# Layer 1: the gate scan in two parts inside two loops, and the layer norm's statistics by groups

### What is the reference?

```python
x = x + jnp.tanh(g_xattn[1]) * _L1_xattn_ref(_layernorm(x, axis=-1), ctx_1024, ctx_1024, ...)

if_in = jnp.concatenate([q, k, v], axis=-1)
ig = jnp.einsum('bsf,hf->bsh', if_in, igate_w) + igate_b
fg = jnp.einsum('bsf,hf->bsh', if_in, fgate_w) + fgate_b
...
log_fg = jax.nn.log_sigmoid(fg)
cs = jnp.cumsum(log_fg, axis=2)
...
log_D = logfg_mat + jnp.swapaxes(ig, -2, -1)
max_log_D = jnp.max(log_D, axis=-1, keepdims=True)
D = jnp.exp(log_D - max_log_D)
qk = jnp.einsum('bhsd,bhtd->bhst', qh, kh / math.sqrt(DH))
C = qk * D
normaliser = jnp.maximum(jnp.abs(jnp.sum(C, axis=-1, keepdims=True)), jnp.exp(-max_log_D))
h = jnp.einsum('bhst,bhtd->bhsd', C / (normaliser + EPS), vh)
```

### What does the change do?

`phase_ln` before layer 1 and `phase_gate_scan` are gone as phases. The norms are done by groups of 8 row chunks on GpSimd: seven groups inside the down projection, the last one, with the statistics of the last tile, at the start of the gate projections. The scan of the first 12 sequences (`FIRST1`) is spread over the last 14 of the 32 steps of the gate projections, and the scan of the other 20 over steps 3 to 10 of the gated memory. The loads of the memory's first sequence are issued inside the gate projections, and the two key loads of a half become one. The loads of two weight matrices in the gate projections come later. The diff, cut to its core:

```diff
+NORM_VALUES, NORM_STEPS, NORM_CHUNKS = (0.5, D / 4.0, 1.0 / D, LN_EPS, -0.5), 10, 8
...
+def group_norms(k, pool, t, g, first):
+    at, b = slice(g * NORM_CHUNKS, (g + 1) * NORM_CHUNKS), (g - first) * NORM_STEPS
...
+    pool.tensor_tensor(diff, st[:, :, 1], st[:, :, 4], ALU.subtract).then_inc(step, 1)
+    pool.tensor_tensor(mean, st[:, :, 1], st[:, :, 4], ALU.add).then_inc(step, 1)
+    pool.tensor_tensor(m2, st[:, :, 2], st[:, :, 5], ALU.add).then_inc(step, 1)
...
+    pool.tensor_tensor(m2, m2, c(LN_EPS), ALU.add).then_inc(step, 1)
+    pool.wait_ge(step, b + 9)
+    pool.tensor_tensor(rstd, m2, c(-0.5), ALU.pow).then_inc(step, 1)
+    pool.wait_ge(step, b + 10)
...
@@ -1521,12 +1567,21 @@
...
                 for s in range(k.NB):
+                    c = s // SEQ
+                    if s % SEQ == 0 and c % GC == 0 and c >= 2 * GC:
+                        g = c // GC - 2
+                        pool.wait_ge(stat_done, NORM_CHUNKS * (g + 1))
+                        group_norms(k, pool, norm, g, 0)
...
                     for c in range(SC):
...
+                for g in range(NT // GC - 2, GROUPS):
+                    pool.wait_ge(stat_done, NORM_CHUNKS * (g + 1))
+                    group_norms(k, pool, norm, g, 0)
             @block.scalar
...
@@ -1584,7 +1639,7 @@
...
-                for c in range(NT + 2):
+                for c in range(NT + 1):
...
@@ -1624,7 +1679,171 @@
...
+FIRST1 = 12
...
+class GateScan:
...
+    def __init__(self, k, ph, name, lo, hi, bi, bf, ps):
...
+        self.rows, self.R, self.bi, self.bf, self.ps = slice(lo * NH1, hi * NH1), (hi - lo) * NH1, bi, bf, ps
...
+    def load(self, sp):
+        for dst, src in ((self.Bi, self.bi), (self.Bf, self.bf)):
+            sp.dma_start(dst[:, :], src[self.rows, :]).then_inc(self.loaded, 16)
+        for at, dst in ((1, self.gf), (3, self.lf), (0, self.gi), (2, self.li)):
+            sp.dma_start(dst[:, :], self.k.gD[self.lo:self.hi, at * NH1:(at + 1) * NH1, :]).then_inc(self.loaded, 16)
+    def store(self, sp):
+        sp.wait_ge(self.a_part, 5)
+        sp.dma_start(self.k.aD[self.rows, :], self.ap[:, :]).then_inc(self.stored, 16)
+        sp.wait_ge(self.m_part, 5)
+        sp.dma_start(self.k.mD[self.rows, :], self.mp[:, :]).then_inc(self.stored, 16)
+    def scalar(self, act, at):
+        s, f, e, cs = self.nc.scalar, self.f, self.e, self.cs
+        if at == 0:
+            act.wait_ge(self.step, 3)
+            s.activation(e[:, :], f[:, :], ACT.Abs).then_inc(self.acts, 1)
+            act.wait_ge(self.acts, 1)
+            s.activation(e[:, :], e[:, :], ACT.Exp, scale=-1.0).then_inc(self.acts, 1)
+        if at == 1:
+            act.wait_ge(self.acts, 2)
+            s.activation(e[:, :], e[:, :], ACT.Ln, bias=1.0).then_inc(self.acts, 1)
+        if at == 2:
+            act.wait_ge(self.step, 8)
+            s.activation(cs[:, :], cs[:, :], ACT.Exp, scale=-1.0).then_inc(self.acts, 1)
+        if at == 3:
+            act.wait_ge(self.turned, 1)
+            s.activation(self.k.floorT[:, :].rearrange("p (c r) -> p c r", c=SC)[:, :, self.rows],
+                         self.ps[:, 0:SC * self.R].rearrange("p (c r) -> p c r", c=SC), ACT.Copy).then_inc(self.floor_ready, 1)
+    def gpsimd_zero(self, pool):
+        pool.memset(self.zero[:, :], 0.0).then_inc(self.zeroed, 1)
+        pool.wait_ge(self.zeroed, 1)
+    def gpsimd(self, pool):
+        a, ra, ap, zero, third, a_part = self.a, self.ra, self.ap, self.zero, self.third, self.a_part
+        pool.wait_ge(self.step, 6)
+        pool.tensor_tensor(third(ap, 0), a[:, :], zero[:, :], ALU.add).then_inc(a_part, 1)
+        pool.wait_ge(a_part, 1)
+        pool.tensor_tensor(ra[:, :], a[:, :], third(ap, 0), ALU.subtract).then_inc(a_part, 1)
+        pool.wait_ge(a_part, 2)
+        pool.tensor_tensor(third(ap, 1), ra[:, :], zero[:, :], ALU.add).then_inc(a_part, 1)
+        pool.wait_ge(a_part, 3)
+        pool.tensor_tensor(ra[:, :], ra[:, :], third(ap, 1), ALU.subtract).then_inc(a_part, 1)
+        pool.wait_ge(a_part, 4)
+        pool.tensor_tensor(third(ap, 2), ra[:, :], zero[:, :], ALU.add).then_inc(a_part, 1)
+    def vector(self, dve, at):
+        v, f, e, cs, a, m, rm, mp, third = self.nc.vector, self.f, self.e, self.cs, self.a, self.m, self.rm, self.mp, self.third
+        step, m_part = self.step, self.m_part
+        if at == 0:
+            v.memset(self.ones[:, :], 1.0).then_inc(step, 1)
+            dve.wait_ge(self.loaded, 96)
+            v.scalar_tensor_tensor(out=f[:, :], in0=self.gf[:, :], scalar=self.Bf[:, :], in1=self.lf[:, :], op0=ALU.add,
+                                   op1=ALU.add).then_inc(step, 1)
+            v.scalar_tensor_tensor(out=a[:, :], in0=self.gi[:, :], scalar=self.Bi[:, :], in1=self.li[:, :], op0=ALU.add,
+                                   op1=ALU.add).then_inc(step, 1)
+        if at == 1:
+            dve.wait_ge(self.acts, 3)
+            v.scalar_tensor_tensor(out=f[:, :], in0=f[:, :], scalar=0.0, in1=e[:, :], op0=ALU.min, op1=ALU.subtract).then_inc(step, 1)
+        if at == 2:
+            dve.wait_ge(step, 4)
+            v.tensor_tensor_scan(cs[:, :], self.ones[:, :], f[:, :], 0.0, ALU.mult, ALU.add).then_inc(step, 1)
+        if at == 3:
+            dve.wait_ge(step, 5)
+            v.tensor_tensor(a[:, 1:S], a[:, 1:S], cs[:, 0:S - 1], ALU.subtract).then_inc(step, 1)
+        if at == 4:
+            dve.wait_ge(step, 6)
+            v.tensor_tensor_scan(m[:, :], a[:, :], a[:, :], -3.0e38, ALU.max, ALU.max).then_inc(step, 1)
+        if at == 5:
+            dve.wait_ge(step, 7)
+            v.tensor_tensor(cs[:, :], cs[:, :], m[:, :], ALU.add).then_inc(step, 1)
+            v.tensor_scalar(third(mp, 0), m[:, :], -1.0, None, ALU.mult).then_inc(m_part, 1)
+        if at == 6:
+            dve.wait_ge(m_part, 1)
+            v.scalar_tensor_tensor(out=rm[:, :], in0=m[:, :], scalar=-1.0, in1=third(mp, 0), op0=ALU.mult,
+                                   op1=ALU.subtract).then_inc(m_part, 1)
+        if at == 7:
+            dve.wait_ge(m_part, 2)
+            v.tensor_copy(third(mp, 1), rm[:, :]).then_inc(m_part, 1)
+        if at == 8:
+            dve.wait_ge(self.acts, 4)
+            v.tensor_scalar(cs[:, :], cs[:, :], DH1 ** 0.5, 1e-8 * DH1 ** 0.5, ALU.mult, ALU.add).then_inc(step, 1)
+            dve.wait_ge(m_part, 3)
+            v.tensor_tensor(rm[:, :], rm[:, :], third(mp, 1), ALU.subtract).then_inc(m_part, 1)
+        if at == 9:
+            dve.wait_ge(m_part, 4)
+            v.tensor_copy(third(mp, 2), rm[:, :]).then_inc(m_part, 1)
+    def tensor(self, pe):
+        R = self.R
+        pe.wait_ge(self.step, 9)
+        for c in range(SC):
+            mm = self.nc.tensor.transpose(self.ps[:, c * R:(c + 1) * R], self.cs[:, c * P:(c + 1) * P], self.k.ident[0:R, 0:R])
+        mm.then_inc(self.turned, 1)
...
+class MemoryLoads:
...
+    def arguments(self, sp, n):
+        k, i, rows = self.k, n % RING1, slice(n * NH1, (n + 1) * NH1)
+        sp.dma_start(k.AT[i][0:3 * NH1, :], k.aD[rows, :].rearrange("h (r s) -> (h r) s", r=3)).then_inc(self.am_loaded[i], 16)
+        sp.dma_start(k.MV[i][3 * NH1:3 * NH1 + 3, :].rearrange("r (h s) -> r h s", h=NH1),
+                     k.mD[rows, :].rearrange("h (r s) -> r h s", r=3)).then_inc(self.am_loaded[i], 16)
+    def keys(self, sp, n, half):
+        sp.dma_start(self.both[n % RING1][half * DH1:(half + 1) * DH1, :].rearrange("d (r o e) -> d r o e", r=2, o=2),
+                     self.k.ctxpD[n].rearrange("(o d) (r e) -> d r o e", o=2, r=2)).then_inc(self.kq_loaded[n % RING1], 16)
+    def queries(self, sp, n, half):
+        sp.dma_start(self.q[n % RING1][half * DH1:(half + 1) * DH1, :].rearrange("d (o e) -> d o e", o=2),
+                     self.k.xpD[n].rearrange("(o d) (r e) -> r d o e", o=2, r=2)[half]).then_inc(self.kq_loaded[n % RING1], 16)
+    def values(self, sp, n):
+        sp.dma_start(self.va[n % RING1][:, :], self.k.valD[n]).then_inc(self.v_loaded[n % RING1], 16)
+def phase_gate_projections(k, gw, q8, bi, bf, memory):
@@ -1659,10 +1878,16 @@
...
-        STEPS, AT, GROUP = 5, (4, 12), 4
+        STEPS, AT, GROUP = 5, (5, 12), 4
...
+        scan = GateScan(k, ph, "scan", 0, FIRST1, bi, bf, ph.ps("ps_floor", [P, 512]))
+        SCAN, EARLY = FIRST1 + 6, FIRST1 + 10
+        norm, stat_done = norm_tiles(ph), ph.sem("stat_done")
+        LAST_GROUP = k.NC // NORM_CHUNKS - 1
+        LATE = TB // P
+        ROWS = 2 * RING1 + 1 + 3 * RING1 + 1
...
             @block.sync
@@ -1678,18 +1903,38 @@
...
                 for s in range(RING):
...
-                for i in range(2):
-                    sp.dma_start(w8[i][:, :], q8["raw"][i]).then_inc(w8_loaded[i], 16)
                 for s in range(k.NB):
...
+                    if s < 4 and s % 2:
+                        sp.dma_start(w8[s // 2][:, :], q8["raw"][s // 2]).then_inc(w8_loaded[s // 2], 16)
+                    if s == FIRST1 + 1:
+                        for i in range(RING):
```

(157 more changed lines are left out.)

105 lines of the change are left out of this document (10 added, 95 removed).

### What does the profiler show before the change?

One profiled execution on the slowest core, in us unless ns is written; L12 is line 12 of the kernel. 1 busy time (PEld: TensorE's weight loads), 2 busy tenths in 40 slices (PEclk: granted clock), 3 DMA queues, 4 the chain that ended last, 5 costly groups with the idle time before them and its releaser, 6 DMA issues. The chain is left out here.

```text
span 1684.5 us, 26733 instructions; the slowest of 8 cores (1675.9 to 1684.5 us)
## 1 busy us (share of the span) xinstructions
PE 1419.1 (84%) x9602; PEld 936.0 (56%) x9602; DVE 1266.9 (75%) x2305; ACT 930.0 (55%) x1491; POOL 471.7 (28%) x548
## 2 busy tenths in 40 slices
PE   7888897999999799959977569996986799766698
PEld 5677675455443244448865357874434587534455
DVE  4888887799799979957768548887897865584643
ACT  4566674777478768886824534442863343266231
POOL 4766762000000000013340137776373001004100
PEclk8899999999999899979989889998997898999799
DMA  6442221333355456678858576662700000000000
GB/s 190 132 132 64 64 76 38 151 151 125 125 163 177 163 186 200 175 256 278 301 183 263 172 185 190 192 190 72 237 1 26 14 14 2 0 1 25 1 1 26
DMA packets 107011, 208.15 MB, mean 124 GB/s; under 512 B 14208, under 2 KB 51968, under 8 KB 105856
## 3 DMA queue, kind: packets, MB, share of 16 engines
q1 hardware_dynamic: 106880, 206.45, 38.5%
HBM read 132.94 MB, written 73.40 MB: 122 GB/s over the span
## 5 line engine op out<-in xcount | busy, mean ns | idle before, releaser
L1061 PE MATMUL q4b_ps_u<-X,wuT_high 128*128 128x512 f16 x384 | 115.7, 383 | 6.2 <-PEq L72 2.5
L1061 PE MATMUL q4c_ps_u<-X,wuT_high 128*128 128x512 f16 x384 | 114.7, 380 | 0.8 <-PEq L72 0.8
L1061 PE MATMUL q4a_ps_g<-X,wgT_high 128*128 128x512 f16 x384 | 114.6, 380 | 0.0
L1611 PE MATMUL q4d_ps_d<-wdT_high,uq 128*128 128x256 f16 x384 | 66.8, 279 | 16.1 <-DVE uq L1556 16.1
L2062 ACT ACTIVATE mlstm_E<-mlstm_ps_a 128x512 f32<-128x512 f32 x96 | 57.2, 596 | 39.3 <-PE mlstm_ps_a L2000 26.4
L276 PE MATMUL att_ps_o<-uq 128*128 128x256 f16 x384 | 52.8, 292 | 27.9 <-issue 27.9
L2129 DVE TENSOR_TENSOR mlstm_C<-mlstm_ps_qk,mlstm_E 128x512 f32<-128x512 f32 x96 | 65.3, 681 | 12.2 <-PE mlstm_ps_qk L2021 9.5
L1061 PE MATMUL q4b_ps_u<-X,wuT_low 128*128 128x512 f16 x192 | 73.5, 383 | 0.0
L1061 PE MATMUL q4c_ps_u<-X,wuT_low 128*128 128x512 f16 x192 | 73.1, 381 | 0.0
L1061 PE MATMUL q4a_ps_g<-X,wgT_low 128*128 128x512 f16 x192 | 72.8, 379 | 0.0
L1528 POOL TENSOR_TENSOR q4d_vp<-q4d_ctx,q4d_vmean 128x256 f32<-128x256 f32 x64 | 45.1, 726 | 89.5 <-DMA values<-q4d_vp 68.9
(11 more groups left out here) (693 smaller groups left out, 4469.6 us busy)
## 6 DMA issues: line engine op xcount, KB each, us to landing
units<-q4a_gate SPq DMA_DIRECT2D x24, 512.0 KB, 2.7
q4b_gate<-units SPq DMA_DIRECT2D x24, 512.0 KB, 4.1
units<-q4b_gate SPq DMA_DIRECT2D x24, 512.0 KB, 4.9
q4c_prod<-units SPq DMA_DIRECT2D x24, 512.0 KB, 4.2
units<-q4c_prod SPq DMA_DIRECT2D x24, 512.0 KB, 4.9
q4d_o<-units SPq DMA_DIRECT2D x24, 512.0 KB, 7.4
values<-q4d_vp SPq DMA_DIRECT2D x32, 260.0 KB, 4.6
mlstm_va<-values SPq DMA_DIRECT2D x32, 260.0 KB, 3.7
```

The costliest lines, as they stand in the source:

```text
L1061: mm = nc.tensor.matmul(out[:, b * TB:(b + 1) * TB], weights[:, h * H0 + j * P:h * H0 + (j + 1) * P], xp[:, (part * DH + h) * TB:(part * D ...
L1611: mm = nc.tensor.matmul(ps_d[c % BANKS][:, j * D:(j + 1) * D], part_of(c * HQ4 + h // 2, o)[:, h % 2 * TB + j * P:h % 2 * TB + (j + 1) * P ...
```

### How fast was the old version?

| | before |
|---|---|
| median of 3 runs | 1689.42 us (1684.49 to 1770.72) |
| profiled execution, its own time | 1686.18 us |
| span of the profile (slowest core) | 1684.5 us |
| spans of the 8 cores | 1675.9 to 1684.5 us |
| TensorE busy, share of the span | 1419.1 us, 84% |
| VectorE | 1266.9 us, 75% |
| ScalarE | 930.0 us, 55% |
| GpSimd | 471.7 us, 28% |
| granted TensorE clock, mean of a core | 0.925 to 0.931 |

### What did the forecast say?

The prediction took a chain of phases, with no other work for engines between two barriers, as the bound. 32.2 - 4 - 7 = 21 us off some 1686 us gave 1665 us, between 1655 and 1678.

### Faster or slower?

Change in run time: -0.36%.

The kernel takes 1682.61 us (median of 20 runs) against 1688.78 us before (20 runs). The ratio is 0.9964, with a 95% interval of 0.9949 to 0.9979: 6 us shorter, a small difference but a real one. A range of 1655 to 1678 us had been given, so the time lies above it.

A forecast was written before the change was run, and what follows sets the result against it.

The forecast's parts named there:

- The gain: Gaps around the norm and the scan with the memory's fill: 4.4 and 27.8 us go, 32.2 us in all, at most.
- the second sequence's loads: Start of the gated memory: the second sequence's keys are still loaded after the barrier, as before; no size given.
- The memory: Gated memory, bound by TensorE: floor's transposes with their ScalarE wait, two table loads, five GpSimd operations cost 7 us.
- The projections: Gate projections: memory's first-sequence loads, scan's loads, about 7 us of VectorE work and table loads cost 4 us.
- GpSimd's norms inside the down projection: Down projection: GpSimd's groups should be hidden; no cost in the sum.
- The rival named in the prediction: Inserted pieces stall fully, 15 us in projections, 24 in memory: 39 against 32 won, time 1693 us; no own chance given.

### Why was the prediction wrong?

The forecast was 1665 us: 32.2 us won in the gaps between phases, 4 us given back in the gate projections and 7 us in the gated memory. Measured were 1682.61 us against 1688.78, a ratio of 0.9964 (0.9949 to 0.9979). The main cause of the small gain is that the memory's loop, whose TensorE was busy 158.6 of 170 us before, gave back 15.0 us (178.1 to 193.1, means of 8 cores), and 14.1 us of the memory's time were the scan inserted there: with that scan left out of the memory alone, the memory took 179.0 us and the kernel 1669.25 us, a ratio of 0.9877, some 15 us shorter. The rest of the loss was in the gate projections, 10.2 us.

- The gain. Two gaps of 7.0 and 31.3 us shrank to 2.6 and 4.4 us, 31.3 us in all against 32.2 forecast. This term was right. But 4.5 us of it only moved: the memory's first loads were taken into the projections, and with them put back after the barrier the gap was 11.1 us instead of 4.4, the memory 4.5 us and the projections 1.8 us shorter. TensorE waited for the second sequence's loads instead. I had said that those stay after the barrier, and did not draw the consequence. (In the memory this 4.5 us and the 4.8 us won by the merged key load, below, about cancel, so its 15.0 us are close to the scan's 14.1.)
- The memory, the step that failed most: 7 us forecast, 15.0 measured. I had counted the floor's transposes, two table loads and five GpSimd operations by how long they last, and left out VectorE's pieces and ScalarE's Abs and Exp. What a piece costs is how long the work behind it on the same in-order engine is held, and what TensorE's clock does then. ScalarE's Abs and Exp stood ahead of the next sequence's decay and waited 2.1 us for VectorE's part, which comes at the end of VectorE's iteration; one iteration later Ln cost two table loads, 2.56 us. On core 0 they held ScalarE for 2.9 and 3.0 us, and in the 12 us from the first to the second TensorE's mean clock was 0.57; with the scan left out of the memory it was 1.00 there on every core. With these pieces replaced by one Copy of 0.4 us, two sequences took 10.9 us instead of 17.7, and the memory 184.3 us instead of 193.1. So 8.8 us by the traces, to about 1 us, belong to ScalarE's first pieces; by the kernels' times it was about 4 us, with overlapping intervals. How the 8.8 divide between the wait for VectorE and the table loads stays open.
- The remaining 5.3 us, by difference, lie mostly where the other pieces of the scan stand: three intervals there took 20.4 us against 16.2 without the scan. On core 0 GpSimd's five operations held its inverse root for 4.1 us, VectorE waited 1.3 us for it, and TensorE 1.9 us for VectorE's product behind that; TensorE's wait for the floor was 1.1 us. Of these, only the GpSimd operations and the floor were in my list. They were not taken out one by one.
- The clock. The forecast left it out. Over the memory its mean was 0.986 before, 0.940 after, 0.965 without the scan and 0.967 with the Copy, while TensorE's busy time for the same matmuls was 166.2, 174.4, 169.5 and 169.6 us: 4.9 of the scan's 14.1 us are slower matmuls, and nearly all of these go with ScalarE's first pieces; the rest is waiting. Before, the lower clock fell into the scan's phase, in which TensorE had almost nothing to do: on core 0 it was 0.50 from 948 to 980 us, with TensorE busy for 3.2 of 32 us.
- The projections: 4 us forecast, 10.2 measured (71.4 to 81.6). Taken out one at a time, the inserted computation gave back 2.2 us, the memory's first loads 1.8 and the later issue of two weight loads 0.9, where kernels with unchanged projections differ by 0.8. Some 5 us stay open. In part the causes hide each other: without the computation ScalarE waited 6.2 us instead of 3.4 for the stores of the gate sums in steps 26 to 29 of the 32, and without the loads TensorE still waited 1.8 us for VectorE there; no kernel had both taken out. The moved statistics and GpSimd's norms were not taken out either; GpSimd is busy for 21.2 us in this stage against 11.8 before, beside VectorE at 63.0 against 58.8.
- GpSimd's norms inside the down projection were hidden, as forecast: that stage took 131.2 us before and 131.7 after.
- The merged key load I had not counted at all. It is worth 4.8 us on the good side: with the high and the low part of the keys loaded apart the memory took 197.9 us and the kernel 1687.60, a ratio of 0.9991 against 0.9964.
- The rival named in the prediction, every inserted piece stalling its loop in full for 39 us, was nearer in kind than my sum, and too large: 25.2 us were given back, against 11 in my sum.

The Trainium skill, in "ScalarE: Activation LUTs", section "What ACT_TABLE_LOAD costs", gives 1283 ns for the load and about 1380 ns for a drain with it, 2.66 us for every switch to a different set of functions. The trace agrees on the first and not on the second: the load takes 1.28 us, the function starts 1.29 us after the load's start (995.14 to 996.43), and the load starts 0.02 us after the end of the activation before it. The two loads, to Ln and back to Exp, took 2.56 us together here, and the measurement decides.

### What carries over to other kernels?

Work moved from a phase of its own into a loop is not priced by its duration, but by what it makes the next instruction of that engine wait for: put a piece only where its inputs are surely there, and keep functions that need another table out of a loop that needs its own table every few microseconds. In a loop in which TensorE is nearly always busy, add to each stall of a few microseconds the half clock that may follow. A load taken ahead of a barrier helps only if the next one is not what is waited for then; read the fill of the ring, not the first load.

### What did the runs show of the hardware that was not expected?

- Two hold-ups of ScalarE of about 3 us, with a TensorE wait of 2.3 us at the first, went with the lower clock level of a TensorE that was otherwise busy: 0.57 on average over 12 us, with 46 matmuls, against 1.00 and 108 matmuls in 12 us of the kernel without the scan. Later TensorE waited 1.9 us for VectorE, was busy for only 5.9 us in each of two stretches of 8 us, and kept a clock of 1.00 on that core, while five of the other seven had 0.73 to 0.89 in those sequences. So a short stall can bring the lower clock or not.
- Two key transfers of 128 KB merged into one of 256 KB land later, 5.4 us against 3.2, make the values' landing 6.4 us instead of 3.4, and lift the busy share of the queues from 0.65 to 0.88 (means of 8 cores) for the same loads. The kernel is still faster by it, a ratio of 0.9964 against 0.9991, and the issuing queue is spared two issues of 0.6 us per sequence.
